# GNN of four pre-norm layers: edges with equal ends leave the relation gathers, and a rearranged second GCN pass

## The chip, the cores and the metric

The kernel runs on one core of a Trainium2 chip, in one launch. The metric is the device time of the launch in microseconds (us), as the median of three runs.

## The reference, cut to what matters

A graph of 3125 nodes with 256 features and 53125 edges: 25000 random pairs in both directions and one loop for each node, sorted by dst. Each of four layers adds its result to x.

```
src = concatenate([_s, _d, arange(3125)]); dst = concatenate([_d, _s, arange(3125)])   # sorted by dst
h = relu(layernorm(x)); x = x + sage(h)   # out = h @ Ws.T + segment_sum(w_e * h[src], dst) @ Wn.T; out / |out|
h = relu(layernorm(x)); x = x + gcn(h)    # twice: dinv * segment_sum((dinv * (h @ W))[src]) + b, a relu between; one more loop a node
h = relu(layernorm(x)); x = x + hops(h)   # twice: k = 0.5 * dinv * segment_sum(w_e * (dinv * k)[src]) + 0.5 * h; relu(k) @ W.T + b
h = relu(layernorm(x)); x = x + rgcn(h)   # two layers of:
    xt  = einsum('ni,rio->rno', h, W)                     # 8 relations, 256 x 256 each
    msg = relu(xt[edge_type, src] + b)
    h   = segment_sum(msg, dst)
```

What matters here is the last layer. An edge with src equal to dst, of type r, adds to node n the row relu(xt[r, n] + b) of n itself.

## The kernel before, in words

Nodes are padded to 25 tiles of 128. The edges come in order of dst as 416 chunks of 128, one edge on each partition (`edges`, fields src, dst, weight, type). `window(t)` (line 83) gives the chunks in which a tile's edges may lie: the expected place, with four standard deviations on each side. If an edge lies outside, a flag is set, and each engine branches to a general path under `If(irregular(...))`; otherwise the path of this case is taken.

The stages follow one another.

**Preparation** loads, transposes weights on TensorE and prepares the edge numbers. VectorE's `index_relations` (L1329) makes `idx_rel`, the row of the relation table that each edge reads.

**Sage** runs over 50 half tiles (`HALVES`), by a loop over i that is written out in the same order on TensorE, VectorE and ScalarE. VectorE makes one-hots of src and dst, TensorE makes of them the blocks of a dense 3200 x 3200 matrix of weights and one of counts (PSUM banks are evicted by VectorE and ScalarE in turn), and the blocks are stored in DRAM. In the same loop `permute` (L824, its matmuls at L831) regroups each tile's edges, with the one-hots `slot_hot` and `bucket_hot`, and two or more half tiles behind follow the products of the sage layer itself. Behind the loop stands the check that no edge was dropped. GpSimd does nothing in this stage.

**gcn1, gcn2, hop1, hop2** are dense passes (`DENSE`): `dense_visits` streams the dense matrix (that of counts in gcn, of weights in the hops), one tile of columns at a time, against the rows in SBUF. `static_tiles(visits, parts, ending)` (L414) writes out such a pass on one engine: for every tile first the visits, then the parts, each a pair of a lag in tiles and a function; `ending` is the order of the parts behind the last tile. In gcn2, TensorE's parts are the transpose of the rows of the tile before and then the product with W2, both with lag 1. On VectorE `gcn2_product` (lag 2: bias, product, layernorm, the table of hop1) stands before `gcn2_rows` (lag 1: adds three pieces of sums and scales). ScalarE copies the transposed rows and takes the root of the variance.

In hop2 the parts also hold the layernorm and the products of the first relation layer: four groups of two relations for each tile. VectorE's `relations` (L1365, the addition of the bias at L1371) evicts them, ScalarE takes the relu, and its queue stores them as `table_rel`.

**rel1 and rel2** are the two relation passes. In each one GpSimd issues an indirect DMA for each of the 416 chunks, which gathers 128 rows of 256 fp32 into a ring of 32 slots (`gathered`). A quad of four slots is given back by TensorE's semaphore `quad_free`. VectorE makes one-hots of dst for up to four chunks at a time (L1767, ring of 12). TensorE adds up a tile over its window with one visit for each chunk: two matmuls at L1021, for 600 visits in a pass. Behind each tile there is a `pe.drain()` (L1026). In rel1 the sums are then transposed and multiplied with the second weights (L762, 16 matmuls a tile), and VectorE and ScalarE make the second tables. In rel2 the sums are added to x and stored.

```
for c in range(CHUNKS):
    slot = c % GRING
    if c % QUAD == 0:
        pool.wait_ge(quad_free, pi * (QUADS - 1) + c // QUAD + 1)
    pool.indirect_dma_start(gathered[:, slot * D:(slot + 1) * D], None, tables[n], ...)
```

## Time and profile before

| | |
|---|---|
| median of three runs | 3143.49 us (3127.04 to 3161.36) |
| the profiled execution | 3128.11 us, its span 3126.3 us, mean granted TensorE clock 0.90 |
| TensorE matmuls (PE) | 2524.0 us busy (81%), 12757 |
| VectorE (DVE) | 1277.5 us (41%), 2758 |
| ScalarE (ACT) | 556.2 us (18%), 1692 |
| GpSimd (POOL) | 823.5 us (26%), 867, of which 804.3 us are the 832 gathers |
| DMA | 361.5 MB, 116 GB/s in the mean |
| chain that ended last | PE 62%, issue 19%, DVE 11%, others 2% or less each |

The profile is of one execution. PE is TensorE's matmuls and PEld its weight loads, which overlap them. "Busy" doesn't count register, branch, semaphore and DMA-issuing instructions. The mean clock of 0.90 is of full speed. The stages follow one another, so that a share of the span is a mean over stages with different limits; a stretch of time has to be read by itself.

### The profile page before, as it was taken

Reading aid. Unit: us, or ns where it says so; the run is one execution under the profiler, and the core shown is the slowest. Engines: PE = TensorE matmul, PEld = TensorE weight load, DVE = VectorE, ACT = ScalarE, POOL = GpSimd, SP = SyncE. Lnnn points to the kernel's source line nnn. Section 1 sums busy time; section 2 is a strip of 40 time slices with the busy share of each in tenths; the row PEclk is TensorE's granted clock in tenths of the full one; section 3 lists DMA queues with packets and bytes.
Section 4 is the critical chain, followed back from the end, with each engine's and each line's share of the span. In section 5 each row is a group of like instructions: output and inputs, shape, how many; then the busy total and the mean of one; then the engine's idle time right before and its main releaser. Section 6 shows DMA issues by size and latency. Waiting matters only on the chain.

```text
span 3126.3 us, 33591 instructions
## 1 busy us (share of the span) xinstructions
PE 2524.0 (81%) x12757; PEld 1927.6 (62%) x12758; DVE 1277.5 (41%) x2758; ACT 556.2 (18%) x1692; POOL 823.5 (26%) x867
## 2 busy tenths in 40 slices
PE   6699999999798899999999966787868845455546
PEld 4488888888554588887777734454545524344434
DVE  7778888786476611113333332232223212122111
ACT  1255555555100000001111110111111100000000
POOL 2000000000000000000000036565656456766665
PEclk9799999999899999999999987888888877777777
DMA  2022222222364344444444343343434333333332
GB/s 70 17 96 96 96 96 96 95 95 96 132 222 145 117 153 153 152 143 129 149 146 138 117 144 101 120 131 119 130 117 134 113 109 98 101 94 91 98 94 84
DMA packets 144213, 361.50 MB, mean 116 GB/s; under 512 B 21408, under 2 KB 85006, under 8 KB 144042
## 3 DMA queue, kind: packets, MB, share of 16 engines
q1 hardware_dynamic: 45940, 194.06, 17.9%
q0 software_dynamic: 39936, 109.11, 12.2%
q10 hardware_dynamic: 58166, 56.07, 5.2%
q8 instruction: 106, 1.74, 0.2%
q14 instruction: 65, 0.53, 0.1%
HBM read 242.08 MB, written 117.07 MB: 115 GB/s over the span
## 4 chain that ended last, share of the span: by engine, by line
PE 62%; issue 19%; DVE 11%; PEld 2%; ACT 2%; POOL 2%; another core or an unknown queue 1%; DMA 1%; PEldq 0%; DVEq 0%; ACTq 0%; SPq 0%; POOLq 0%
PE agg L942 21%; PE agg L1021 13%; PE y L762 11%; PE agg L842 5%; PE y L803 3%; PE prod L755 3%; PEld agg L1021 2%; POOL gathered L668 2%; DVE gathered L1457 1%; PE turn_ps L740 1%; ACT gathered L1125 1%; PE agg L831 1%; PE y L806 1%; DVE slot_hot L1434 1%
## 5 line engine op out<-in xcount | busy, mean ns | idle before, releaser
L668 POOL DMA_INDIRECT gathered<-table_rel,idx_rel x832 | 804.3, 967 | 2273.8 <-DMA table_rel<-t_sb 1848.2
L1021 PE MATMUL agg<-gathered,stream 128*128 128x256 f32 x2400 | 615.0, 413 | 371.5 <-issue 346.3
L1021 PEld LDWEIGHTS agg<-gathered,stream 128*128 128x128 f32 x2400 | 494.7, 208 | 496.0 <-issue 423.9
L942 PE MATMUL agg<-t_sb,stream 128*128 128x256 f32 (+1 forms) x1875 | 380.5, 365 | 8.1 <-DMA stream<-counts_dense 8.1
L942 PE MATMUL agg<-gathered,stream 128*128 128x256 f32 (+1 forms) x1875 | 379.4, 361 | 0.1
L942 PEld LDWEIGHTS agg<-t_sb,stream 128*128 128x128 f32 (+1 forms) x1875 | 301.2, 161 | 83.3 <-issue 10.9
L942 PEld LDWEIGHTS agg<-gathered,stream 128*128 128x128 f32 (+1 forms) x1875 | 298.6, 159 | 73.3 <-issue 0.4
L842 PE MATMUL agg<-h_sb,stream 128*128 128x257 f32 x1250 | 336.2, 393 | 0.0
L1066 ACT COPY turned<-turn_ps 128x256 f32<-128x256 f32 (+2 forms) x100 | 40.3, 403 | 1329.6 <-PE turn_ps L740 1140.0
L803 PE MATMUL y<-gathered,relw 128*128 128x128 f32 x1300 | 237.9, 291 | 24.4 <-ACT t_sb L1142 17.9
L803 PEld LDWEIGHTS y<-gathered,relw 128*128 128x128 f32 x1300 | 220.1, 193 | 50.6 <-ACT t_sb L1142 23.4
L1767 DVE SCALAR_TENSOR_TENSOR stream<-iota,tilebase,edges 128x512 f32<-128x512 f32 (+1 forms) x316 | 206.9, 719 | 104.9 <-remote 59.7
L842 PEld LDWEIGHTS agg<-h_sb,stream 128*128 128x128 f32 x1250 | 215.7, 192 | 21.4
L1371 DVE TENSOR_TENSOR y_sb<-y,relb_sb 128x512 f32<-128x512 f32 x176 | 120.7, 692 | 220.2 <-DMA table_rel<-y_sb 96.4
L1125 ACT ACTIVATE gathered<-gathered,recs 128x128 f32<-128x128 f32 x650 | 195.4, 394 | 67.8 <-DVE gathered L1457 67.8
L762 PE MATMUL y<-relw,turned 128*128 128x512 f32 x400 | 194.5, 642 | 13.8 <-ACT turned L1066 10.1
L1722 DVE TENSOR_TENSOR x_sb<-agg,x_sb 128x256 f32<-128x256 f32 x25 | 10.6, 425 | 443.0 <-PEq L1026 360.2
L762 PE MATMUL y<-relw,normed_t 128*128 128x512 f32 x400 | 175.9, 593 | 0.5 <-ACT normed_t L1072 0.5
L762 PEld LDWEIGHTS y<-relw,turned 128*128 128x128 f32 x400 | 80.0, 206 | 114.6 <-issue 99.6
L806 PE MATMUL y<-gathered,relw 128*128 128x128 bf16 x650 | 144.5, 222 | 0.0
L762 PEld LDWEIGHTS y<-relw,normed_t 128*128 128x128 f32 x400 | 74.1, 190 | 84.5 <-issue 83.7
L1084 ACT ACTIVATE y_sb<-y_sb 128x512 f32<-128x512 f32 x176 | 110.6, 628 | 60.7 <-ACT y_sb L1084 46.0
(186 smaller groups left out, 1943.6 us busy)
## 6 DMA issues: line engine op xcount, KB each, us to landing
table_rel<-y_sb ACTq DMA_DIRECT2D x176, 256.0 KB
stream<-weights_dense SPq DMA_DIRECT2D x50, 832.0 KB, 4.4
stream<-counts_dense SPq DMA_DIRECT2D x50, 800.0 KB, 4.4
stream<-weights_dense SPq DMA_DIRECT2D x50, 768.0 KB, 4.3
weights_dense<-stream SPq DMA_DIRECT2D x25, 832.0 KB, 3.4
weights_dense<-stream SPq DMA_DIRECT2D x25, 768.0 KB, 3.2
gathered<-table_rel,idx_rel POOLq DMA_INDIRECT x832
counts_dense<-t_sb SPq DMA_DIRECT2D x25, 416.0 KB, 4.0
```

Source lines behind the costliest of these rows:

```text
L668: pool.indirect_dma_start(gathered[:, slot * D:(slot + 1) * D], None, tables[n], bass.IndirectOffsetOnAxis(ap=idx_rel[:, c:c + 1], axis=0) ...
L755: mm = pe.matmul(to, rows_t[:, k, :], w, start=(k == 0), stop=(k == len(blocks) - 1))
L762: mm = pe.matmul(y_ps[g][:], rows_t[:, k, :], relw[:, k, 2 * g:2 * g + 2, :], start=(k == 0), stop=(k == KB - 1))
L803: pe.matmul(bank[:, k * D:k * D + P], src_hot[:, h % 2, at_, :], pair_hot[:, h % 2, at_, 0, :], start=first, stop=True, skip_group_check=True)
L806: mm = pe.matmul(bank[:, k * D + P:(k + 1) * D], upper(src_hot[:, h % 2, at_, :]), upper(pair_hot[:, h % 2, at_, 1, :]), start=False, stop ...
L842: mm = pe.matmul(sums("sage", t)[:, 0:D + 1], stream[:, t % 2, s * P:(s + 1) * P], table("sage", s), start=False, stop=s == TILES - 1, ski ...
L942: mm = pe.matmul(sums(n, t)[:, 0:width], of[:, s * P:(s + 1) * P], table(n, s), start=s == 0, stop=n in ("hop1", "hop2") and s == TILES - ...
L1021: mm = pe.matmul(agg[t % 2][:, 0:D], rel_hot[:, hot % HOT_RING, c - first, :], gathered[:, slot * D:(slot + 1) * D], start=c == lo, stop=c ...
L1084: nc.scalar.activation(pair, pair, ACT.Relu).then_inc(S[n, "y_in_sbuf"], 1)
L1125: last = nc.scalar.activation(pair_hot[:, h % 2, j, 0, :], pair_hot[:, h % 2, j, 1, :], ACT.Copy, scale=recs[:, t % RECS, 2, c:c + 1])
L1371: nc.vector.tensor_tensor(rows[:, 2 * g:2 * g + 2, :], y_ps[g][:], relb_sb[:], ALU.add).then_inc(S[n, "y_added"], 1)
L1767: nc.vector.scalar_tensor_tensor(rel_hot[:, hot % HOT_RING, 0:end - first, :], iota[:].unsqueeze(1).broadcast_to([P, end - first, P]), til ...
```

## The change

*Own edges leave the gathers.* VectorE marks the edges whose src equals dst. A scan over them, with two matmuls on TensorE, gives each own edge and each other edge a new place; this is done by `own_passed`, `new_places` and `new_rows`, behind the first three half tiles of sage. In the stage of sage GpSimd scatters the 416 chunks of edge records (16 bytes on each partition) into `near_dram` (`move_near`): first the other edges, in order, as RC = 392 chunks, then the own ones, 25 chunks. The array was filled with pads by two stores on SP's queue. After the last `permute` it is loaded into the space of `slot_hot` and `bucket_hot` as `near`. Behind the last half tile VectorE checks the places (`check_near`) and makes `idx_rel` for the 392 chunks.

The relation passes then gather 392 chunks each, with the narrower windows of `near_window` (568 visits in a pass).

*Own edges are added by count.* In hop1 VectorE makes one-hots of the own edges' dst and type (`own_onehots`), TensorE counts them with 49 matmuls of 8 columns (`count_own`), and the counts are copied to `c_self` (a node by 8 relations). `own_rows` adds, for each tile, the 8 table rows in SBUF times their counts: for the first relation layer in hop2 (lag 5, into ht), for the second in rel1 (lag 3, into xt). `rel1_rows` adds ht to the sums.

*gcn2 is rearranged.* TensorE's product has lag 2 and stands before the transpose (lag 1). On VectorE the rows stand first, and the product has lag 3. The last two steps of the norm and the scaling into hop1's table move from VectorE to ScalarE (`gcn2_table`, lag 3).

```diff
+    OTHERS = E - N
+    RC = -(-OTHERS // (P * QUAD)) * QUAD
+    RQ = RC // QUAD
+    RS = TILES
+    RT = RC + RS
...
+    def near_window(t):
+        def spread(k):
+            part = min(1.0, k * P / N)
+            return MARGIN * math.sqrt(OTHERS * part * (1.0 - part))
+
+        first, last = OTHERS * t * P / N - spread(t), OTHERS * min(N, (t + 1) * P) / N + spread(t + 1)
+        hi = RC if t == TILES - 1 else min(RC, (int(last) // P + 2) // 2 * 2)
+        return max(0, int(first) // P // 2 * 2), hi
...
+            sp.wait_ge(s_const, 13)
+            for lo, hi in PAD_PARTS:
+                sp.dma_start(near_dram[0:RT * P].rearrange("(p c) f -> p (c f)", p=P)[:, lo * 4:hi * 4],
+                             pads[:, 0:(hi - lo) * 4]).then_inc(s_next, 16)
...
+            def move_near():
+                pool.wait_ge(s_hot, RANKED // 2 + 1)
+                nc.gpsimd.iota(number_e, pattern=[[P, CHUNKS]], base=0, channel_multiplier=1,
+                               allow_small_or_imprecise_dtypes=True).then_inc(s_const, 1)
+                pool.wait_ge(s_next, 16 * 4)
+                pool.wait_ge(s_idx, 1)
+                for c in range(CHUNKS):
+                    pool.indirect_dma_start(near_dram, bass.IndirectOffsetOnAxis(ap=idx_rel[:, c:c + 1], axis=0),
+                                            edges[:, c, :], None).then_inc(s_sorted, 16)
+                pool.wait_ge(s_sorted, 16 * CHUNKS)
+                pool.wait_ge(permuted, TILES)
+                pool.dma_start(work[:, 0:RT * 4], near_dram[0:RT * P].rearrange("(p c) f -> p (c f)", p=P)
+                               ).then_inc(s_srt, 16)
...
+            def gathers(chunks):
+                for pi, n in enumerate(RELS):
+                    for g in range(REL // 2):
+                        pool.wait_ge(pair_stored[g], 16 * TILES * (pi + 1) + 1)
+                    for c in range(chunks):
+                        slot = (pi * chunks + c) % GRING
+                        if c % QUAD == 0:
+                            pool.wait_ge(quad_free, pi * (chunks // QUAD - 1) + c // QUAD + 1)
+                        pool.indirect_dma_start(
+                            gathered[:, slot * D:(slot + 1) * D], None, tables[n],
+                            bass.IndirectOffsetOnAxis(ap=idx_rel[:, c:c + 1], axis=0)
+                        ).then_inc(s_scat[slot // QUAD], 16)
+
+            pool.wait_ge(s_idx, 2)
+            with pool.If(irregular(pool) > 0):
+                gathers(CHUNKS)
+            with pool.Else():
+                gathers(RC)
...
+            pe.wait_ge(s_hot, RANKED // 2 + 1)
+            pe.matmul(own_before, lower_b[:], own_b, start=True, stop=True)
+            pe.matmul(own_total, ones_b[:], own_b, start=True, stop=True).then_inc(s_ranked, 1)
...
+            def count_own(t, b):
+                if t == 6:
+                    pe.wait_ge(s_hot, RANKED // 2 + 2)
+                    for to in range(TILES):
+                        for k in range(2):
+                            if to + k < RS:
+                                mm = pe.matmul(own_counts[:, to * REL:(to + 1) * REL], own_hot[k][:, to + k, :],
+                                               own_type[:, to + k, :], start=to == 0 and k == 0, stop=True,
+                                               skip_group_check=True)
+                    mm.then_inc(s_ranked, 1)
...
-                     "gcn2": [(1, lambda t, b: turn("gcn2", halves[0:1], t)),
-                              (1, lambda t, b: rows_product("gcn2", t, [w2_sb[:]]))],
-                     "hop1": [],
+                     "gcn2": [(2, lambda t, b: rows_product("gcn2", t, [w2_sb[:]])),
+                              (1, lambda t, b: turn("gcn2", halves[0:1], t))],
+                     "hop1": [(1, count_own)],
...
+            act.wait_ge(s_next, 16 * 4)
...
+            def gcn2_table(t, b):
+                n = "gcn2"
+                root(n, t)
+                act.wait_ge(s_rstd, 2 * (len(NORMED) + t + 1))
+                nc.scalar.activation(ht(t), xt(t), ACT.Relu, scale=small[:, 0, 3:4], bias=small[:, 0, 4:5]
+                                     ).then_inc(s_scaled, 1)
+                act.wait_ge(s_scaled, TILES + t + 1)
+                nc.scalar.activation(table("hop1", t), ht(t), ACT.Copy, scale=dinv[:, t, 1:2]
+                                     ).then_inc(S[n, "table_ready"], 1)
+
             parts = {
-                "gcn2": [(2, lambda t, b: root("gcn2", t)), (1, lambda t, b: copy_turned("gcn2", 1, t))],
+                "gcn2": [(3, gcn2_table), (1, lambda t, b: copy_turned("gcn2", 1, t))],
...
+            nc.vector.tensor_tensor(own_b, edges[:, :, 0], edges[:, :, 1], ALU.is_equal).then_inc(s_hot, 1)
+
+            def own_passed():
...
+                prep(nc.vector.tensor_copy(mixed, own_total))
+                prep(nc.vector.tensor_tensor_scan(passed_own, mixed, mixed, 0.0, ALU.add, ALU.max))
+                prep(nc.vector.tensor_tensor(rank, passed_own, mixed, ALU.subtract))
+                prep(nc.vector.tensor_tensor(rank, rank, own_before, ALU.add))
+                dve.sem_inc(s_carry, 1)
+
+            def new_places():
+                dve.wait_ge(s_const, 14)
+                prep(nc.vector.scalar_tensor_tensor(mixed, rank, 2.0, number_e, ALU.mult, ALU.subtract))
+                prep(nc.vector.scalar_tensor_tensor(mixed, mixed, float(RC * P), own_b, ALU.add, ALU.mult))
+                prep(nc.vector.tensor_tensor(rank, number_e, rank, ALU.subtract))
+                prep(nc.vector.tensor_tensor(rank, rank, mixed, ALU.add))
+
+            def new_rows():
+                place, lane = passed_own.bitcast(I32), mixed.bitcast(I32)
+                prep(nc.vector.tensor_copy(place, rank))
+                prep(nc.vector.tensor_scalar(lane, place, P - 1, None, ALU.bitwise_and))
+                prep(nc.vector.tensor_scalar(place, place, TSHIFT, None, ALU.logical_shift_right))
+                nc.vector.scalar_tensor_tensor(idx_rel[:], lane, float(RT), place, ALU.mult, ALU.add
+                                               ).then_inc(s_idx, 1)
+
+            def check_near():
+                dve.wait_ge(s_srt, 16)
+                dve.wait_ge(s_const, 14 + len(FIRST_RUNS) + len(END_RUNS) + 2)
+                prep(nc.vector.tensor_tensor(near_in, near[:, :, 1], near_first, ALU.is_ge))
+                prep(nc.vector.tensor_tensor(near_under, near[:, :, 1], near_end, ALU.is_lt))
+                prep(nc.vector.tensor_tensor(near_in, near_in, near_under, ALU.mult))
+                prep(nc.vector.tensor_reduce(drops[:, 3:4], near_in, AXX, ALU.add))
+                nc.vector.scalar_tensor_tensor(idx_rel[:, 0:RC], near[:, 0:RC, 3], float(NPAD), near[:, 0:RC, 0],
+                                               ALU.mult, ALU.add).then_inc(s_idx, 1)
...
+            placing = (own_passed, new_places, new_rows)
...
+                if i < len(placing):
+                    placing[i]()
+                if i == 2 * TILES - 1:
+                    check_near()
...
-                norm_rows(n, step, t, xt(t), ht(t))
-                step(nc.vector.tensor_scalar(table("hop1", t), ht(t), d(t, 1), None, ALU.mult))
-                dve.sem_inc(S[n, "table_ready"], 1)
+                dve.wait_ge(S[n, "std_ready"], t + 1)
+                if t:
+                    dve.wait_ge(S[n, "table_ready"], t)
+                nc.vector.reciprocal(small[:, 0, 3:4], small[:, 0, 2:3]).then_inc(s_rstd, 1)
+                dve.wait_ge(s_rstd, 2 * (len(NORMED) + t) + 1)
+                nc.vector.scalar_tensor_tensor(small[:, 0, 4:5], small[:, 0, 0:1], -1.0, small[:, 0, 3:4],
+                                               ALU.mult, ALU.mult).then_inc(s_rstd, 1)
...
+            def own_onehots(t, b):
+                if t == 2:
+                    step(nc.vector.tensor_tensor(own_at[0], near[:, RC:RT, 1], tilebase[:, 0:RS], ALU.subtract))
+                    step(nc.vector.tensor_scalar(own_at[1], own_at[0], float(P), None, ALU.add))
+                    step(nc.vector.tensor_tensor(own_type, near[:, RC:RT, 3:4].broadcast_to([P, RS, REL]),
+                                                 iota[:, 0:REL].unsqueeze(1).broadcast_to([P, RS, REL]),
+                                                 ALU.is_equal))
+                    for hot, at in zip(own_hot, own_at):
+                        step(nc.vector.tensor_tensor(hot, iota[:].unsqueeze(1).broadcast_to([P, RS, P]),
+                                                     at.unsqueeze(2).broadcast_to([P, RS, P]), ALU.is_equal))
+                    dve.sem_inc(s_hot, 1)
+                if t == 10:
+                    dve.wait_ge(s_ranked, RANKED + 2)
+                    step(nc.vector.tensor_copy(c_self.rearrange("p t r -> p (t r)"), own_counts))
+
+            def own_rows(n, t):
+                rows, _ = relation_rows(n, t)
+                to = ht(t) if n == "hop2" else xt(t)
+                dve.wait_ge(S[n, "y_in_sbuf"], (t + 1) * (REL // 2))
+                for r in range(REL):
+                    if r == 0 and n == "hop2":
+                        step(nc.vector.tensor_scalar(to, rows[:, r, :], c_self[:, t, r:r + 1], None, ALU.mult))
+                    else:
+                        step(nc.vector.scalar_tensor_tensor(to, rows[:, r, :], c_self[:, t, r:r + 1], to,
+                                                            ALU.mult, ALU.add))
+
+            def rel1_rows(t, b, own=False):
...
+                if own:
+                    step(nc.vector.tensor_tensor(post[:, 0:D], agg[b][:, 0:D], ht(t), ALU.add))
+                else:
+                    step(nc.vector.tensor_copy(post[:, 0:D], agg[b][:, 0:D]))
...
-            static_tiles(None, [(2, gcn2_product), (1, gcn2_rows)],
-                         [(1, gcn2_rows), (2, gcn2_product), (1, gcn2_product)])
-            static_tiles(None, [(1, hop1_rows)])
+            static_tiles(None, [(1, gcn2_rows), (3, gcn2_product)])
+            static_tiles(None, [(1, hop1_rows), (1, own_onehots)])
...
+            static_tiles(None, [(1, hop2_rows), (5, own1), (4, rel), (2, hop2_product)],
+                         [(1, hop2_rows), (5, own1), (4, rel), (2, hop2_product), (4, own1), (3, rel), (1, hop2_product),
+                          (2, rel), (1, rel), (3, own1), (2, own1), (1, own1)])
...
+                static_tiles(tile_onehots("rel1"),
+                             [(1, lambda t, b: rel1_rows(t, b, own=True)), (3, own2),
+                              (2, lambda t, b: relations("rel1", t))],
+                             [(1, lambda t, b: rel1_rows(t, b, own=True)), (3, own2),
+                              (2, lambda t, b: relations("rel1", t)), (1, lambda t, b: relations("rel1", t)),
+                              (2, own2), (1, own2)])
+                static_tiles(tile_onehots("rel2"), after["rel2"])
```

Not shown are the buffers, two more matrices of limits that `check_near` compares with (set by 52 memsets and two iotas on GpSimd, behind the load of `near`), and the waits of the general path, which count the scatters too.

## Rows read from the trace of the kernel before

**Rows 1.** Busy time by stage; the columns are named in the first line.
```profile
core 0: us, PE busy (x) PEld busy (x) DVE busy (x) ACT busy (x) POOL busy (x), PEclk, DMA share, GB/s
116.00:817.00 701.00, 639.18 (x4902) 575.47 (x4902) 530.74 (x1017) 371.75 (x1309) 0.00 (x0) 0.96 0.22 89
...
936.00:1086.00 150.00, 126.98 (x699) 72.17 (x698) 93.10 (x292) 13.59 (x49) 0.00 (x0) 0.99 0.40 137
1086.00:1368.00 282.00, 282.00 (x1297) 247.79 (x1296) 41.74 (x109) 0.29 (x1) 0.00 (x0) 0.99 0.47 149
1368.00:1838.00 470.00, 465.21 (x1806) 332.37 (x1804) 154.17 (x350) 83.93 (x175) 0.00 (x0) 1.00 0.41 134
1838.00:2508.00 670.00, 487.99 (x1650) 321.40 (x1650) 180.79 (x284) 69.22 (x124) 402.66 (x416) 0.84 0.41 124
2508.00:3126.00 618.00, 330.09 (x1200) 259.11 (x1200) 114.47 (x184) 0.63 (x1) 401.64 (x416) 0.73 0.33 95
```

**Rows 2.** Groups by line: busy us, mean ns | idle before, releasers; 1838:2508, then 2508:3126.
```profile
L668 POOL DMA_INDIRECT gathered<-table_rel,idx_rel x416 | 402.7, 968 | 2038.8 <-DMA table_rel<-t_sb 1809.1 <-issue 118.3 <-PE agg L1021 85.1
L1021 PE MATMUL agg<-gathered,stream 128*128 128x256 f32 x1200 | 284.9, 393 | 87.7 <-issue 87.0
L762 PE MATMUL y<-relw,turned 128*128 128x512 f32 x400 | 194.5, 642 | 13.8 <-ACT turned L1066 10.1 <-issue 3.7
...
L668 POOL DMA_INDIRECT gathered<-table_rel,idx_rel x416 | 401.6, 965 | 235.0 <-issue 119.4 <-PE agg L1021 41.9 <-DMA table_rel<-t_sb 39.1
L1021 PE MATMUL agg<-gathered,stream 128*128 128x256 f32 x1200 | 330.1, 433 | 283.8 <-issue 259.2 <-DMA gathered<-table_rel,idx_rel 24.0
```

**Rows 3.** GpSimd's timeline in the first pass: start us, us, instruction [idle before].
```profile
1894.80 0.94 POOL L668 DMA_INDIRECT gathered<-table_rel,idx_rel  x1 [0.30 <-issue]
1904.67 0.94 POOL L668 DMA_INDIRECT gathered<-table_rel,idx_rel  x1 [8.93 <-PE agg L1021]
...
2088.21 1.16 POOL L668 DMA_INDIRECT gathered<-table_rel,idx_rel  x1 [0.30 <-issue]
2089.67 1.02 POOL L668 DMA_INDIRECT gathered<-table_rel,idx_rel  x1 [0.30 <-issue]
```

**Rows 4.** The chain of waits, 2500:2600: start us, us, what.
```profile
2542.06 20.47 issue
```

**Rows 5.** Groups by line, whole span.
```profile
L1684 DVE SCALAR_TENSOR_TENSOR post<-post,hdinv,h_sb 128x256 f32<-128x256 f32 x50 | 24.2, 485 | 4.6
L820 PE MATMUL agg<-ones_b,gathered 128*128 128x1 bf16 x650 | 23.3, 163 | 15.3 <-DVEq L1446 13.3 <-ACTq L1098 2.0
L1055 ACT ACTIVATE h_sb<-x_sb,shift_all,rstd_all 128x256 f32<-128x256 f32 x25 | 12.6, 588 | 1.4 <-DVE shift_all L1243 1.4
L1349 DVE RECIPROCAL small<-small 128x1 f32<-128x1 f32 x75 | 12.1, 162 | 245.4 <-ACT small L1076 245.4
L1330 DVE SCALAR_TENSOR_TENSOR idx_rel<-edges 128x416 uint32<-128x416 f32 x1 | 0.9, 894 | 0.1
```

**Rows 6.** VectorE's timeline of a tile in the first pass.
```profile
2098.11 0.69 DVE L1371 TENSOR_TENSOR y_sb<-y,relb_sb 128x512 f32<-128x512 f32 x1 [4.24 <-issue]
```

**Rows 7.** The timeline of a tile in gcn2, 1035.5:1043.
```profile
1036.13 0.29 DVE L1630 COPY post<-agg 128x128 f32<-128x128 f32 x1 [0.22 <-DVE t_sb L1672]
...
1037.62 0.33 PE L740 MATMUL turn_ps<-ident,post 128*128 128x128 f32 x1 [0.51 <-DVEq L1662]
...
1038.31 0.70 PE L755 MATMUL prod<-w_sb,turned 128*128 128x256 f32 x2 [0.35 <-ACT turned L1066]
1038.84 4.23 PE L942 MATMUL agg<-gathered,stream 128*128 128x384 bf16 x25
...
1042.25 0.29 DVE L1630 COPY post<-agg 128x128 f32<-128x128 f32 x1 [0.22 <-DVE t_sb L1672]
```

**Rows 8.** Busy time in the middle of sage.
```profile
400.00:500.00 100.00, 95.50 (x754) 86.38 (x752) 83.20 (x156) 58.32 (x207) 0.00 (x0) 1.00 0.22 88
```

**Rows 9.** One line: durations min/median/max ns, first and last start us.
```profile
L831 PE MATMUL agg<-y_sb,slot_hot x600: 229/230/329, 121.1 to 738.7; 128*128 128x130 bf16 x150
```

**Rows 10.** The gathers, as in rows 9.
```profile
L668 POOL DMA_INDIRECT gathered<-table_rel,idx_rel x832: 940/946/1482, 1840.3 to 3108.3; - x167
```

More of the change, by code:

```diff
@@ L117, in last_tile, with tiles_at, runs @@
     def last_tile(quad):
-        return max(t for t in range(TILES) if window(t)[0] < (quad + 1) * QUAD and window(t)[1] > quad * QUAD)
+        return max(t for t in range(TILES)
+                   if near_window(t)[0] < (quad + 1) * QUAD and near_window(t)[1] > quad * QUAD)
+    def tiles_at(c):
+        return [t for t in range(TILES) if near_window(t)[0] <= c < near_window(t)[1]]
+    def runs(of):
+        values = [float(P * of(tiles_at(c))) for c in range(RC)]
+        starts = [c for c in range(RC) if c == 0 or values[c] != values[c - 1]]
+        return [(a, b, values[a]) for a, b in zip(starts, starts[1:] + [RC])]
+    FIRST_RUNS, END_RUNS = runs(min), runs(lambda tiles: max(tiles) + 1)
+    PAD_PARTS = ((0, RT - RT // 2), (RT - RT // 2, RT))
+    PADS = RT - RT // 2
     DENSE = ["gcn1", "gcn2", "hop1", "hop2"]
@@ L139, in build_gnn @@
         sorted_dram = dram("edges_sorted", (CHUNKS * P, 4))
+        near_dram = dram("edges_near", (RT * P + CHUNKS + 1, 4))
         w_dram = dram("weights_dense", (NPAD, NPAD))
@@ L209, in build_gnn @@
         LANE = TILES * P
+        pads = t_sb[:, 5264:5264 + PADS * 4]
+        passed_own, rank, number_e, mixed = (t_sb[:, 3072 + k * CHUNKS:3072 + (k + 1) * CHUNKS] for k in range(4))
+        own_b = t_sb[:, 2848:2848 + CHUNKS // 2].bitcast(BF16)
+        spare = y_sb[:, 1:, :].rearrange("p r d -> p (r d)")
+        near_first, near_end, near_in, near_under = (spare[:, k * RT:(k + 1) * RT] for k in range(4))
+        own_hot = [gathered[:, TILES * D:TILES * D + RS * P // 2].bitcast(BF16).rearrange("p (c d) -> p c d", d=P),
+                   y_sb[:].rearrange("p r d -> p (r d)")[:, 0:RS * P // 2].bitcast(BF16).rearrange(
+                       "p (c d) -> p c d", d=P)]
+        c_self = recs[:].rearrange("p k f s -> p (k f s)")[:, 0:TILES * REL].rearrange("p (t r) -> p t r", r=REL)
+        own_at = [post2n[:, k * 32:k * 32 + RS] for k in range(2)]
+        own_type = post2n[:, 64:64 + RS * REL // 2].bitcast(BF16).rearrange("p (c r) -> p c r", r=REL)
         rel_hot = stream[:].rearrange("p k d -> p (k d)")[:, 0:HOT_RING * HOT_WIDE * P].rearrange(
@@ L474, in irregular @@
         def irregular(eng):
-            return eng.value_load(flag[0:1, 0:1], min_val=0, max_val=2 * CHUNKS * P)
+            return eng.value_load(flag[0:1, 0:1], min_val=0, max_val=3 * CHUNKS * P)
         def dense(of, t, part):
@@ L1549, in _ @@
             dve.wait_ge(s_dropmm, 1)
-            nc.vector.tensor_scalar(flag[:], drops_ps, float(E), None, ALU.add).then_inc(s_flag, 1)
+            nc.vector.tensor_scalar(flag[:], drops_ps, float(2 * E), None, ALU.add).then_inc(s_flag, 1)
             dve.wait_ge(s_flag, 1)
@@ L1769, in visits @@
                                                        tilebase[:, t:t + 1],
-                                                       edges[:, first:end, 1:2].broadcast_to([P, end - first, P]),
+                                                       near[:, first:end, 1:2].broadcast_to([P, end - first, P]),
                                                        ALU.add, ALU.is_equal).then_inc(onehot_ready, 1)
```

67 lines of the change are left out of this document (35 added, 32 removed).

## The prediction

> **What bounds the kernel now.** I read the windows by stage first [rows 1]. The 3126 us fall into the sage stage (701 us), gcn1, gcn2 (150 us), hop1 (282 us), hop2 with the first relation tables (470 us) and two relation passes (670 and 618 us). Up to hop2 TensorE is busy 91 to 100% of each stage except gcn2, where it is busy 127 of 150 us. In the two passes it is busy 488 and 330 us, its clock falls to 0.84 and 0.73, and GpSimd works for the first time: 416 gathers each.
>
> The groups by line say what a pass is made of [rows 2]. GpSimd: 403 us in gathers, 118 us in the 0.30 us between two of them, 85 us waiting for TensorE to free a quad of the ring, and 26 us of other waits; the second pass 402, 119, 42 and 35 us. So a gather costs (403 + 118) / 416 = 1.253 us, and a pass is 521 us of gathers, 77 to 111 us of a full ring, and the ends. [rows 3] show one: 44 gathers are out, then 8.9 us of nothing. The ring fills because TensorE stands still: its idle time before the aggregating matmuls is 87 us and 259 us, of kind "issue". The chain of waits has pieces of it as long as 20 us [rows 4], in which gathers go on and nothing else runs. I have no cause for them; they are a property of the passes that I carry over.
>
> **The change, part by part.** Times are against this profiled execution, 3128.1 us (span 3126.3). The median of the three runs is 15.4 us above it, so I add that at the end.
>
> *Fewer gathers.* 53125 edges, less one loop for each of 3125 nodes, leave 50000, less or more some pairs that are equal by chance (25000/3125 = 8 pairs expected, so 16 edges): 392 chunks in place of 416. Windows shrink from 600 to 568 chunk visits a pass, worked out from both window functions. If GpSimd alone sets a pass, 24 x 1.253 x 2 = 60 us go. If TensorE alone does, 32 visits of 2 matmuls at 285/600 and 330/600 us a visit go: 15 + 18 = 33 us. If all of both passes but the ends shrinks with the gathers, the 632 and 598 us (521 + 85 + 26 and 521 + 42 + 35) lose 24/416: 71 us. A pass is a chain of gathers with the ring's stalls on top, so I take 62, with 33 and 75 as ends.
>
> *The loops by count, in the passes.* own_rows is 8 operations on 128x256 from SBUF at 485 ns [rows 5] with a wait each, 4.2 us a tile on VectorE. In the first pass VectorE is busy 181 of 670 us, and right where the new work stands, between rel1_rows and the additions of y, it is idle, 4.24 us in the tile shown [rows 6]: hidden, and if that gap were gone, TensorE's relation product of 7.8 us (195/25) would still cover it. It has a side cost: a gather that runs beside such a two-input operation takes 1.16 or 1.02 us, not 0.94 [rows 3], so 105 us of them at 6% is +5 us. In hop2 VectorE is busy 154 of 470 us; 4.2 us more per tile of 19 us lie under the dense matmuls, because VectorE waits there for ScalarE's root (most of the 245 us before its reciprocals [rows 5]). Only the end of hop2 has no cover: four relation products of some 8 us each wait for the additions of the tile before, which now stand behind own_rows once or twice: +4 us, bounds 0 and 8. The three that come last (12.6 us) run while the second weights load.
>
> *Second gcn pass.* A tile takes 1042.25 - 1036.13 = 6.12 us [rows 7]. TensorE needs 4.23 us for the sums, 1038.84 - 1038.31 = 0.53 for the product's two matmuls and about a quarter of that for the transpose, 4.9 in all; the rest is a loop: its transpose waits for VectorE's rows, which stand behind VectorE's norm of the tile before, which waits for the product. The change puts the rows first on VectorE, the product two tiles back, its norm three back, and gives two 256-wide operations to ScalarE. VectorE, busy 93/25 = 3.7 us a tile now, gives three 256-wide operations for a tiny one, which leaves room for its waits; ScalarE, busy 0.5 us a tile, gets two of 12.6/25 = 0.5 us [rows 5]. Both stay below TensorE's 4.9. So 24 x 1.2 = 29 us go. The tail up to hop1 stays, since the last product waits for ScalarE either way. If VectorE's and ScalarE's handovers made 5.5 us a tile, 15 us would go: bounds 15 and 29.
>
> *hop1.* Two one-hot tables of 3200 elements on VectorE, which is busy 42 of 282 us: hidden (8 us once, in a tile of 11 us). TensorE has no free time at all there: 49 products of 8 columns. Nearest is the one-column product [rows 5]: (23.3 + 15.3) / 650 = 0.06 us. +3 to +5 us, I take 4.
>
> *Prep and sage.* New: 416 scatters of 16 bytes a partition on GpSimd, which was idle; 12 operations of 416 columns on VectorE at the head of sage (0.4 to 0.9 us each, 0.89 for the one that the profile has [rows 5]), 5 at the end; two fills of near_dram on SP's queue before the weights, two small matmuls. VectorE is 83% busy and TensorE 96% in mid-sage [rows 8], so VectorE's 8 us at the head mostly count: +7. On SP the three groups of weight loads stand behind the fills, and on ScalarE the first weigh; both are needed only near the end of the 116 us before sage: +1. The reload of near and 52 memsets on GpSimd come after the last permutation at 739 us [rows 9] and take some 10 us, with check_near at about 785 us: free if the scatters are done.
> When are they? new_rows stands at the third half tile. A half tile lasts 13 us (701/50 less the tail), so they start at about 739 - 43 x 13 = 178 us. At 1.02 + 0.30 us, the price of a gather beside a busy VectorE, 416 take 549 us: done at 727. They may then cost VectorE some time in return, which no row excludes: I take +4, bounds 0 and 40. Sage in all +12.
>
> **Sum**: -62 + 5 - 29 + 4 + 4 + 12 = -66. 3128 - 66 = 3062, and with the 15 us of the median 3077; I say 3075. With all ends good 3128 - 75 - 29 + 3 = 3027 and with all bad 3128 - 33 + 8 - 15 + 8 + 5 + 48 = 3149, each before the 15 us. Its own range is 3040 to 3120. A run of this kernel cannot tell under 1% (31 us; the three shown spread over 34), so faster means below 3112.
>
> **Rivals.**
> *The scatters come late (slower).* Everything behind check_near waits for GpSimd. It has (785 - 10 - 178) / 416 = 1.43 us for each; from there on each 0.1 us costs 42 us, and 1.59 us eats the whole 66. The longest gather of the profile is 1.48 us [rows 10]; with its 0.30 at every scatter they end at 918, check_near slips by 143 us, and the time is 3077 + 143 = 3220. For it: VectorE is three times as busy in sage as in the passes. Against it: the median gather is 0.946 and few are above 1.1. 10%.
> The Trainium skill's page "SBUF — State Buffer", section "SBUF: two separate sides", has a rule that speaks for this rival: while VectorE runs a two-port operation, such as an fp32 copy within SBUF, GpSimd is locked out and can't write its descriptors. The same page's section on bandwidth pools gives about 620 ns for such a DMA alone and 3100 ns beside a copy; by that, as an estimate, all 416 could take up to 1290 us. By the rule the trace agrees weakly: the passes hold no such copies, only the two-input operations beside which a gather grew by 8 to 20%.
> *TensorE stands still in sage too.* The pieces of 20 us appear only where GpSimd issues. The ring's stalls are (85 + 26 + 42 + 35) / 832 = 0.23 us a gather. If 416 scatters cost sage as much, +94 us: 3170. Against it: the 400 products of the tables in the first pass, under the same gathers, take 195 us with 14 us of idle time, near those of hop2; only the matmuls that read the gathered rows stand still. 10%.
> *The passes are bound by TensorE, not the gathers.* Then 33 us go, not 62: 3106. For it: in the first pass TensorE's 488 us plus its idle 87 are near the whole pass. 12%.
> *The change does not do what it says*: an edge outside its narrower window, or over 3200 own edges, would raise the flag and the general path would run, for far more than 1000 us. The windows keep four standard deviations and the own slots 75 to spare over 3125, with 16 needed. Under 1%.
>
> **The numbers.** Forecast 67%, late scatters 10%, stalled sage 10%, TensorE-bound passes 12%. The likeliest gives 3075. To 3035 and 3145 it holds the forecast with its bounds, the third rival and a milder form of the first two; what is left out is about 2 in 10. Faster by over 1%: nine tenths of the forecast and most of the third rival, a little of the others: 0.75. Within 1%: 0.13. Slower by over 1%: 0.12.
>
> **What would show it.** 784 gathers, with the same 1.25 us from one to the next; each pass 25 to 40 us shorter; gcn2 at about 121 us with 4.9 us a tile; the last scatter before 740 us and no VectorE wait at check_near; hop1 at 286; hop2 within 5 us of before. I am wrong if the sage stage grows by more than 30 us, if gathers number 832, if a pass keeps its 618 or 670 us, or if gcn2's tile stays above 5.5 us.

## The result and the profile after

The changed kernel takes 3297.5 us in the median of ten runs (3180.8 to 3556.1), against 3142.5 us before (3114.8 to 3169.9): slower by 4.9% in the medians. The ratio of 1.022 (95% interval 1.015 to 1.029) is made only from the runs within 1.5% of the fastest, and as this kernel's own times scatter by 12%, most of its runs are worse than that. Both numbers say slower; the interval of the ratio leaves open only whether by more than 2%. The forecast was 3075 us, and faster. The profiled execution took 3349.4 us, its span 3347.5.

First the busy time by stage, with the stages' new borders, to be laid beside [rows 1].

```profile
core 0: us, PE busy (x) PEld busy (x) DVE busy (x) ACT busy (x) POOL busy (x), PEclk, DMA share, GB/s
116.00:1111.00 995.00, 706.33 (x4902) 605.49 (x4902) 542.68 (x1033) 372.45 (x1309) 513.76 (x469) 0.83 0.17 64
1231.00:1351.00 120.00, 115.37 (x699) 73.29 (x698) 71.43 (x243) 36.63 (x95) 0.00 (x0) 0.99 0.51 172
1351.00:1633.00 282.00, 282.00 (x1340) 247.92 (x1339) 49.05 (x114) 2.51 (x5) 0.00 (x0) 0.99 0.46 147
1633.00:2112.00 479.00, 468.80 (x1812) 334.18 (x1811) 233.23 (x530) 84.05 (x175) 0.00 (x0) 1.00 0.40 133
2112.00:2755.00 643.00, 470.10 (x1586) 306.36 (x1586) 267.44 (x474) 69.32 (x124) 382.36 (x392) 0.85 0.41 124
2755.00:3347.00 592.00, 297.67 (x1136) 239.09 (x1136) 115.11 (x186) 0.63 (x1) 380.33 (x392) 0.75 0.32 93
```

Sage takes 995 us where it took 701, with the same 4902 matmuls. gcn1 is 1 us longer, gcn2 30 us shorter, hop1 the same, hop2 9 us longer, the passes are 27 and 26 us shorter. One stage has lost 294 us, and the others together have won 73.

Where in sage? The next rows are 50-us slices of that stage.

```profile
600.00:650.00 50.00, 34.12 (x196) 27.01 (x195) 22.23 (x42) 14.55 (x51) 39.34 (x35) 0.74 0.15 51
650.00:700.00 50.00, 10.04 (x24) 5.62 (x23) 0.28 (x2) 0.00 (x0) 38.13 (x40) 0.50 0.03 2
700.00:750.00 50.00, 6.67 (x16) 3.77 (x16) 0.00 (x0) 0.65 (x2) 35.79 (x38) 0.50 0.02 2
...
850.00:900.00 50.00, 48.45 (x386) 43.94 (x385) 40.00 (x76) 26.73 (x96) 0.00 (x0) 1.00 0.25 99
```

From 650 to 750 us TensorE does 40 matmuls, where after the last scatter it does 386 in 50 us. VectorE and ScalarE have almost nothing to do, GpSimd alone goes on. Counted by matmuls done, the changed kernel is 98 us behind the kernel before at 600 us already, in stretches that are slowed but not stopped, and loses most of the rest from 634 to 836 us. The scatters' own line has the last start at 821.3 us. TensorE starts again with it and, after 14 us of waiting for VectorE, is at full pace from 836 us on:

```profile
L698 POOL DMA_INDIRECT edges_near<-edges,idx_rel x416: 955/962/4407, 177.4 to 821.3; - x139
```

The timeline of the bad stretch (start us, us, instruction, idle before; PEld is the weight load):

```profile
657.41 0.59 PE L923 MATMUL agg<-h_sb,stream 128*128 128x257 f32 x1 [1.14 <-issue]
657.54 0.96 POOL L698 DMA_INDIRECT edges_near<-edges,idx_rel  x1 [0.30 <-issue]
658.11 0.29 PEld L923 LDWEIGHTS agg<-h_sb,stream 128*128 128x128 f32 x1 [1.11 <-issue]
658.81 0.96 POOL L698 DMA_INDIRECT edges_near<-edges,idx_rel  x1 [0.30 <-issue]
658.81 0.59 PE L923 MATMUL agg<-h_sb,stream 128*128 128x257 f32 x1 [0.81 <-issue]
659.50 0.29 PEld L923 LDWEIGHTS agg<-h_sb,stream 128*128 128x128 f32 x1 [1.11 <-issue]
```

TensorE's four instructions here, two matmuls and two weight loads, wait for nothing that the profile shows ("issue"). They start 0.70 us apart, one at a time, where weight load and matmul together otherwise take 0.38. Elsewhere in the stretch most starts lie 1.40 us apart, and three times nothing starts for over 21 us, like the 20 us of [rows 4], but in a stage that had no indirect transfer before.

### The profile page after: what moved, and what is told of

Its sections match the earlier page's. It is cut to its first block, busy times and chain, and to the rows that moved or that the text cites. A ratio compares the mean times of both kernels' runs of the same rounds, so it can differ in the third digit from the quotient of the medians.

```text
span 3347.5 us, 34346 instructions
## 1 busy us (share of the span) xinstructions
PE 2532.7 (76%) x12680; PEld 1926.4 (58%) x12681; DVE 1443.8 (43%) x3104; ACT 582.4 (17%) x1742; POOL 1297.6 (39%) x1291
## 4 chain that ended last, share of the span: by engine, by line
PE 53%; issue 20%; DVE 10%; another core or an unknown queue 5%; PEld 4%; PEldq 4%; ACT 3%; POOL 1%; DMA 0%; ACTq 0%; DVEq 0%; SPq 0%; POOLq 0%
PE agg L1025 22%; PE y L843 9%; PE agg L1115 6%; PE agg L923 5%; PEld agg L1115 4%; PEldq L1120 4%; PE y L884 3%; PE prod L836 3%; DVE gathered L1594 1%; ACT gathered L1219 1%; DVE stream L1949 1%; POOL gathered L740 1%; PE y L887 1%; DVE y_sb L1561 1%
## 5 line engine op out<-in xcount | busy, mean ns | idle before, releaser
L740 POOL DMA_INDIRECT gathered<-table_rel,idx_rel x784 | 762.7, 973 | 1535.0 <-DMA table_rel<-t_sb 1115.3
L1115 PE MATMUL agg<-gathered,stream 128*128 128x256 f32 x2272 | 561.8, 405 | 359.4 <-issue 305.5
L1115 PEld LDWEIGHTS agg<-gathered,stream 128*128 128x128 f32 x2272 | 458.6, 204 | 464.6 <-issue 388.5
L698 POOL DMA_INDIRECT edges_near<-edges,idx_rel x416 | 510.5, 1227 | 198.0 <-issue 134.4
L923 PE MATMUL agg<-h_sb,stream 128*128 128x257 f32 x1250 | 357.6, 408 | 37.7 <-issue 37.3
L884 PE MATMUL y<-gathered,relw 128*128 128x128 f32 x1300 | 257.5, 306 | 161.9 <-issue 113.1
L884 PEld LDWEIGHTS y<-gathered,relw 128*128 128x128 f32 x1300 | 230.6, 203 | 209.5 <-issue 126.8
L1949 DVE SCALAR_TENSOR_TENSOR stream<-iota,tilebase,work 128x512 f32<-128x512 f32 (+1 forms) x288 | 192.8, 739 | 14.9 <-issue 10.2
L1622 DVE COPY stream<-y 128x256 f32<-128x256 f32 (+1 forms) x108 | 44.6, 413 | 352.6 <-issue 163.8
L1235 ACT COPY stream<-y 128x256 f32<-128x256 f32 (+1 forms) x217 | 78.3, 361 | 500.0 <-PE y L887 250.1
```

What stands on the lines that cost most here:

```text
L698: pool.indirect_dma_start(near_dram, bass.IndirectOffsetOnAxis(ap=idx_rel[:, c:c + 1], axis=0), edges[:, c, :], None).then_inc(s_sorted, 16)
L884: pe.matmul(bank[:, k * D:k * D + P], src_hot[:, h % 2, at_, :], pair_hot[:, h % 2, at_, 0, :], start=first, stop=True, skip_group_check=True)
L923: mm = pe.matmul(sums("sage", t)[:, 0:D + 1], stream[:, t % 2, s * P:(s + 1) * P], table("sage", s), start=False, stop=s == TILES - 1, ski ...
L1115: mm = pe.matmul(agg[t % 2][:, 0:D], rel_hot[:, hot % HOT_RING, c - first, :], gathered[:, slot * D:(slot + 1) * D], start=c == lo, stop=c ...
L1949: nc.vector.scalar_tensor_tensor(rel_hot[:, hot % HOT_RING, 0:end - first, :], iota[:].unsqueeze(1).broadcast_to([P, end - first, P]), til ...
```

## The experiments

Two questions: do the scatters alone turn the change, and what about them holds TensorE? "Beside" means that the 416 scatters write the edge records into an array which nobody reads; the row numbers of the gathers are then made behind hop2. Each time stands against the kernel before as measured along with it (medians 3136 to 3141 us).

**One part at a time.** gcn2_only is the kernel before with the changed second GCN pass.

> The kernel before with the second GCN pass rearranged and nothing else. In the changed kernel's profile that pass runs at 4.70 us a tile against 5.95 before (first to last sum matmul), 31 us less over 25 tiles. If that gain is the pass's own, this kernel is 28 to 32 us faster than before (about 1.0%). The rival, that it is only work put off into hop1 or hop2, expects a difference of less than 10 us and the later stages longer by what gcn2 is shorter.

Measured: 3110.3 us, 30 us less, ratio 0.990 (0.985 to 0.995). The pass runs at 4.70 us a tile by the same count, and hop1 takes the 272 us that it took, from its first sum matmul to that of hop2. The gain is the pass's own.

no_scatters is the changed kernel without them:

```diff
-                for c in range(CHUNKS):
-                    pool.indirect_dma_start(near_dram, ...)
-                pool.wait_ge(s_sorted, 16 * CHUNKS)
```

> The changed kernel without its 416 scatters: SyncE stores the edges as they are into the array that is loaded back, and the check of places adds nothing. So the relation passes gather 392 chunks of the edges in their old order and the own slots hold the last 25 chunks; the output is another, all other work is that of the change. Theory 1, the scatters alone turn the change: this kernel is where the prediction put it without its sage term for GpSimd, 60 to 85 us faster than before, with a sage stage of about 705 to 715 us. Theory 2, the added operations, the reload and the check cost something too: the stage stays above 730 us.

Measured: 3034.2 us, ratio 0.970 (0.965 to 0.975): 107 us faster than before, above the 60 to 85 us of theory 1. Sage takes 705 us. All else in the change is a gain, larger than was forecast, and the scatters alone turn it.

**The scatters without the change.** Added to the kernel before, on GpSimd:

```diff
+            pool.wait_ge(built, 14)
+            for c in range(CHUNKS):
+                pool.indirect_dma_start(aside_dram, ...idx_rel[:, c:c + 1]..., edges[:, c, :], None)
```

> The kernel before with 416 scatters of the edge records (16 bytes a partition) on GpSimd from the third half tile of sage on, into an array that nobody reads; nothing else waits for them before the relation passes, and the row numbers are a plain count. No new places, no reload, no check, no added work on VectorE or TensorE in sage. Theory 1, the stream of indirect DMAs itself makes TensorE stand still: sage grows by 100 to 400 us, other executions differ among themselves by as much, and TensorE's starts in the bad stretches lie 0.70 or 1.40 us apart as in the changed kernel. Theory 2, the waits that the change hangs into sage (places, reload, check) cost the time: sage grows by less than 15 us.

Measured: 3575.0 us (3523 to 3651), 435 us slower. Theory 1 holds: gcn1 starts 399 us later in the profiled execution, TensorE's starts in the bad stretch lie 0.70 or, mostly, 1.40 us apart, and the four runs differ by 128 us.

busy_alone has iotas in their place, `nc.gpsimd.iota(stage_rec[:], ...)` 1248 times.

> The kernel before with 1248 small iotas on GpSimd in sage, each waited for, so that GpSimd is busy there but issues no DMA. Theory 1a, it is the DMAs that hold TensorE: no change in sage (under 10 us). Theory 1b, GpSimd's work in SBUF beside VectorE is what costs: sage grows by tens of us, with VectorE's operations longer.

Measured: 3142.2 us, ratio 1.000 (0.997 to 1.004). That GpSimd is busy with such work costs nothing.

sp_stores has the same bytes issued by SyncE, `sp.dma_start(aside_dram[:, c * 4:(c + 1) * 4], edges[:, c, :])`.

> The kernel before with the same 416 transfers of 16 bytes a partition into DRAM, issued by SyncE behind the stores of each half tile and not by GpSimd. Theory 1a, it is GpSimd's way of issuing that holds TensorE: under 15 us. Theory 1b, it is the small packets to DRAM, whoever issues them: tens to hundreds of us, as with the scatters.

Measured: 3152.3 us, ratio 1.004 (1.001 to 1.007). In sage hardly anything is lost (gcn1 starts 2 us later); where the other 9 us of the median arise was not followed up.

pool_direct has the same line, issued by GpSimd.

> The kernel before with the same 416 transfers issued by GpSimd as plain stores, with no row numbers. If any DMA that GpSimd issues holds TensorE, the time is near that of the scatters alone (3575 us); if it is the gathering and scattering by row numbers, it is within 20 us of before.

Measured: 3141.4 us, ratio 1.000 (0.996 to 1.004). The line of these transfers; then the busy time from 165 to 800 us, of this kernel first and of scatters_alone below it:

```profile
L644 POOL DMA_DIRECT2D edges_aside<-edges x416: 537/537/776, 168.6 to 401.1; - x139
```
```profile
165.00:800.00 635.00, 605.90 (x4717) 547.88 (x4715) 489.17 (x938) 350.94 (x1240) 220.52 (x416) 0.99 0.27 97
```
```profile
165.00:800.00 635.00, 288.12 (x1744) 228.79 (x1744) 187.84 (x343) 130.94 (x458) 467.16 (x416) 0.67 0.11 37
```

The queue, the packets (53248 on GpSimd's queue in either kernel), the bytes and the addresses written are the same, and the plain ones even follow each other faster, one in 0.56 us. They are all out by 402 us; up to there TensorE does 1799 matmuls, where it does 1788 in the kernel before and 1289 beside the scatters. Over the whole stretch it does 4717 and 1744. So what holds it is neither GpSimd's queue nor small packets, but the issue of transfers by row numbers; what in that issue does it, no run shows. The granted clock shows the same from its side: 0.67 against 0.99.

**In the dense passes.** scatters_late has the scatters begin when sage is over.

> The kernel before with the same 416 scatters beside it, but begun when sage is over, so that they lie in gcn1, gcn2 and hop1 (TensorE busy there too, 85 to 100%). Theory 1c, what a scatter holds is the start of TensorE's instructions; the dense passes have few and long ones (a third to a half as many starts in 100 us as sage), so they are touched less: under 60 us slower than before. Theory 1d, the hold is by time, whatever TensorE does: 150 us and more, as in sage.

Measured: 3671.4 us, 530 us slower; theory 1c was wrong, and so was its premise: gcn1 has 571 matmuls in 100 us, sage 699. Here are 580 us of it, from 820 us on:

```profile
820.00:1400.00 580.00, 105.45 (x275) 29.36 (x275) 27.43 (x99) 0.00 (x0) 418.55 (x417) 0.51 0.08 20
```

TensorE does 275 matmuls in 580 us; before, it does 643 in the 110 us from 820 on. gcn1 takes 641 us in place of 108, which is 533 us for 416 scatters, 1.28 us for each: TensorE hardly moves for as long as they last.

**In the relation passes.** direct_gathers:

```diff
-                    pool.indirect_dma_start(gathered[...], None, tables[n], ...idx_rel[:, c:c + 1]...)
+                    at = c * 7 * P % (REL * NPAD - P)
+                    pool.dma_start(gathered[...], tables[n][at:at + P])
```

> The kernel before, but in the relation passes GpSimd loads each slot of the ring with 128 neighbouring rows of the table by a plain DMA, with no row numbers; the sums are of other rows, bytes and packets in SBUF are the same size. In the passes of before TensorE's drains behind a tile lasted up to 20 us and more after the last matmul, 307 us in both passes. If the gathers by row numbers hold it, these drains fall under 4 us each, and the passes are those of TensorE's work (some 500 and 350 us); if it is the traffic into the ring, the drains stay.

Measured: 2617.5 us in one run, 524 us less. The sums of both passes (busy, mean ns | idle before, releasers), beside [rows 2]:

```profile
L1020 PE MATMUL agg<-gathered,stream 128*128 128x256 f32 x2400 | 533.5, 382 | 43.4 <-DVE stream L1766 28.5 <-DMA gathered<-table_rel 8.2 <-issue 6.7
```

TensorE's idle time of kind "issue" before the sums falls from 87 + 259 us to 6.7, and no drain behind a tile lasts over 4.1 us, where before some lasted over 30. Packets and bytes on GpSimd's queue are the same in number (39936, 109.11 MB). So the pieces of 20 us that the prediction carried over without a cause are in all likelihood the same hold; that the rows now lie side by side in DRAM is a second difference, which this run doesn't separate. It is a bound and no version to use, since the rows are not those of the edges.

**How a hold ends.** paced is the changed kernel, scatters_paced the kernel before with scatters beside it, each with

```diff
+                if c % QUAD == 0:
+                    pool.wait_ge(built, 14 + int(c * 0.72))
```

> The changed kernel, but before each fourth scatter GpSimd waits until TensorE has built so many blocks (14 groups and 0.72 more for each scatter), so that the scatters go on only while TensorE goes on. Theory 1, TensorE is held for as long as GpSimd issues without a pause: each bad stretch ends after at most four scatters (5 us), the time comes down from a median of 3297 to 3070 to 3130 us, and the runs lie close together. Theory 2, scatters cost TensorE the same each, whenever they are issued: no gain, 3200 us and more.

> The kernel before with the same 416 scatters beside it as in the run of scatters alone, but paced by TensorE's blocks as in the paced changed kernel. The paced changed kernel had a first dense pass that began 145 us later than before. Theory 1, that is a toll of each scatter (0.3 us or so) in which TensorE starts nothing, besides the long stretches: this kernel is 90 to 150 us slower than before. Theory 2, in the paced changed kernel it was mostly the pace, the reload and the check: under 50 us.

Measured: 3178.4 us (3164 to 3187), ratio 1.012 (1.005 to 1.020), and 3303.6 us (3280 to 3318), ratio 1.052 (1.046 to 1.058). The long stretches and the scatter of the times are gone, but paced misses both of its theories (3070 to 3130, 3200 and more), and scatters_paced still loses 162 us, 0.39 us a scatter.

The expectations took it that GpSimd would pause after every four. Its waits in scatters_paced (us in total, times, longest) say otherwise:

```profile
POOL edges_aside L647 <- PE y L816: 196.8, 22, 133.5
```

The longest is the one before the first scatter; 21 are left, 63 us together, for 104 groups of four. Between them up to 46 scatters go out in a row, 75 us long (56 and 93 us in paced). The pace asked for too little: by the times of spread below, 0.72 of TensorE's groups is some 1.4 us (an estimate), while a scatter takes GpSimd 1.33 + 0.30 us here. So GpSimd waits only when TensorE has fallen behind, and that wait ends the hold.

scatters_rests waits after every eight for the transfers, `if c % 8 == 0 and c: pool.wait_ge(s_sorted, 16 * c)`.

> The kernel before with the 416 scatters beside it, where after each eight GpSimd waits until all are landed. If the hold on TensorE is broken by any pause of GpSimd, each burst of 10 us costs a little and this kernel stands near the paced one (3304 us) or below; if a pause has to wait for TensorE and not for the transfers, it is as slow as the scatters alone (3575 us).

Measured: 3213.7 us in one run, 77 us slower. Pauses that know nothing of TensorE help as well, and here no row is longer than eight scatters (18 us).

quarter_of_scatters:

> The kernel before with every fourth of the scatters, 104 of them, each waiting for TensorE's blocks, so one in some 5.6 us of sage. The paced 416 made the kernel 162 us slower (3303.6 against 3141.1 us), 0.39 us for each. If a scatter has a toll of its own, this one costs a quarter, 30 to 50 us. If TensorE is held only when one scatter follows the other without a pause, it costs under 12 us.

Measured: 3136.0 us, ratio 0.998 (0.995 to 1.002). A scatter has no toll of its own, so the 0.39 us above are the price of the rows without a pause.

**Spread thinly.** spread_alone and spread have

```diff
+            for c in range(248):
+                pool.wait_ge(built, 14 + int(c * 1.25))
+                pool.indirect_dma_start(...)
+            # the flag's branch; then the other 168
+                pool.wait_ge(half_free if half_ else sum_ready, at + half_)
+                pool.indirect_dma_start(...)
```

> The kernel before with the same 416 scatters beside it, spread thinly: 248 in sage, each waiting for 1.25 more of TensorE's block groups (about one in 2.5 us), and 168 from the start of gcn1 to the 20th tile of hop1, each behind a half tile of the sums (0.8 in gcn1 and gcn2, 2.25 in hop1). 104 of them cost nothing (3136 against 3141 us), 416 without a pause cost 434 us in sage and 530 in the dense passes. If a pause of about the length of a scatter is enough to let TensorE go on, this kernel is within 25 us of before. If a pause must be longer, it lies in between, 50 us and more.

> The changed kernel with its scatters spread in this way. The reload, the row numbers and the own one-hots move to tile 22 of hop1, the own counts to its end. The check of the places and its 52 memsets are left out, so that edges outside their narrower windows would go unnoticed. If the pause lets TensorE go on, it gives nearly what the changed kernel without any scatter gave, 3034 us: 3040 to 3070, faster than both kernels. If not, 3100 us and more.

Measured: 3138.1 us, ratio 1.001 (0.997 to 1.005), and 3041.8 us (3017 to 3071), ratio 0.967 (0.962 to 0.973). 416 scatters cost nothing when one goes out in 2.5 us in the mean (in rows of one to five mostly), and the change so arranged is 3.3% faster than the kernel before and 8% below the changed one's median. Sage in the profile of spread:

```profile
116.00:821.00 705.00, 639.79 (x4902) 574.99 (x4902) 539.62 (x1031) 371.80 (x1309) 361.74 (x248) 0.96 0.23 89
```

What spread leaves out, the check of places, would need its own way back for the relation passes; that version was not built.

## Why the prediction was wrong, step by step

All steps in us, each from the profiled execution against the one of before. Borders are the first sum matmul of a dense stage, the first gather and the end.

| step | forecast | changed kernel | without scatters |
|---|---|---|---|
| start to gcn1 (prep and sage) | +12 | +294.5 | +4.4 |
| gcn1 | 0 | +0.8 | +0.7 |
| gcn2 to hop1's start | -29 | -29.9 | -29.9 |
| hop1 | +4 | +1.0 | +0.9 |
| hop2 to the first gather | +4 | +7.2 | +7.3 |
| both passes | -57 | -52.4 | -86.1 |
| sum | -66 | +221.2 | -102.7 |

The measured 3297.5 us lie far above the range of 3040 to 3120. *The step that failed* is the term for the scatters' cost inside sage's +12: "They may then cost VectorE some time in return", +4 us, bounds 0 and 40. They cost TensorE, and not VectorE: the stage up to gcn1 grows by 294.5 us, against 4.4 with the scatters away, so 290 us in this execution stand where the sum has 4. The rows were there. The prediction had seen that TensorE stands still for 20 us only where GpSimd gathers [rows 2, 4], and called it a property of the passes. It comes with the instruction that the change was about to put into the stage that TensorE bounds.

*A second term of the same step was too small*: the scatters' own pace. The sum has 1.02 + 0.30 us each, done at 727 us. They began at 177.4, near the forecast 178, but took 1.23 + 0.30 us in the mean, and the last started at 821.3.

*The rival "TensorE stands still in sage too"* had the right mechanism, a tenth of the chance, and the wrong price. It took the ring's stalls, 0.23 us a gather. But with a full ring GpSimd waits itself, and by the runs with pauses that is what ends a hold; in sage nobody stops it. Back to back a scatter costs 0.96 us in sage (gcn1 starts 399 us later with the scatters alone) and 1.28 in gcn1. Its counter-argument, that only the matmuls that read the gathered rows stand still, fails twice. gcn1's sums read no gathered rows and were stopped almost entirely. And in the first pass of before the 50 transposes, which read none either, stand idle for 80 us without a shown cause:

```profile
L740 PE MATMUL turn_ps<-ident,post 128*128 128x128 f32 x50 | 12.6, 339 | 81.9 <-issue 80.2
```

Why the products at L762 are spared is open.

*The rival "late scatters"* didn't happen as told: at the end of sage GpSimd waited 212 us for TensorE's last permutation, not VectorE for GpSimd. But its price was near. Beside a VectorE that keeps its pace, the 248 scatters of spread take 361.74 / 248 = 1.46 us each, 17 of them over 3 us; with the 0.30 between two that is above the 1.43 which it called decisive. At 1.76 us each, an estimate from these figures, all 416 would end at 910 us, 135 us after the 775 that the rival allows: even without the hold they would have come late. By the Trainium skill, page "SBUF — State Buffer", section "SBUF: two separate sides", GpSimd can't write descriptors while VectorE runs a two-port operation. By that rule the trace agrees in part: a third of the scatters beside a busy VectorE are longer than 1.5 us, and 2 of 129 in the stretch from 650 to 821 us, where VectorE rests. The 3100 ns that the Trainium skill's same page gives for such a DMA beside a copy, in its section on bandwidth pools, are reached only by some of those 17, the longest with 4.41 us.

*The gathers*: 784, and (382.4 + 112.0) / 392 = 1.26 us from one to the next, as forecast. The first pass:

```profile
L740 POOL DMA_INDIRECT gathered<-table_rel,idx_rel x392 | 382.4, 975 | 1299.1 <-DMA table_rel<-t_sb 1075.9 <-issue 112.0 <-PE agg L1115 77.8
```

From the first gather to the end, the eleven profiles with 832 gathers take 1276 to 1316 us (mean 1295), the four with 784 take 1200 to 1234 (mean 1218). The gain is 77 us, where the sum had 57 (62 less a side cost of 5) and an upper end of 75. With passes of one kind up to 40 us apart, four profiles can't decide between 62 and "everything shrinks with the gathers" (71), but the bound by TensorE (33 us) is refuted. That the 52 us of the first profile came close to 57 is chance. Why the passes differ among themselves is not shown.

*gcn2*: 29 forecast, 29.9 measured. Two successive transposes of the profile after are 4.77 us apart (4.9 was forecast), and none waits:

```profile
1287.55 0.27 PE L821 MATMUL turn_ps<-ident,post 128*128 128x128 f32 x1
...
1292.32 0.27 PE L821 MATMUL turn_ps<-ident,post 128*128 128x128 f32 x1
```

*hop1, hop2, prep*: 1 where 4 was taken, 7 within bounds 0 and 8, and 4.4 for the whole head with the scatters away, where 8 was taken. None of them matters. In the prediction's own figures, "all ends good" leaves out the 8 us of prep and sage that it holds certain (3035, not 3027), and a gather of 1.16 us is 23% above 0.94, not 20: neither moves the forecast.

## What to carry to other kernels

An instruction's worst effect can lie on an engine that neither runs it nor waits for it. When a change brings an operation into a new stage, look in the old one for idle time of every engine beside it, above all time that no semaphore explains, and price it for a stage in which nothing makes the issuing engine pause. If GpSimd must issue many indirect transfers beside TensorE, leave about as much pause as transfer between them: tie each to TensorE's progress, over as many stages as there are, instead of sending them in one row. Then look in GpSimd's timeline whether it does pause: a condition that TensorE has always met already holds nothing back.

## What the runs showed of the hardware

While GpSimd issues indirect transfers back to back (one in 1.27 us), TensorE falls, sometimes for 200 us and more, into starting one instruction in 0.70 us or in a multiple of it, and at 1.2 GHz (clock 0.50). 416 such transfers cost 435 us in sage and 530 in gcn1; with rests after each eight 77 us, with few pauses and rows of up to 46 without one 162; 416 spread to one in 2.5 us, or 104 to one in 6, nothing; 416 plain transfers of the same bytes on the same queue, one in 0.56 us, nothing. Open is what TensorE lacks in such a stretch, and what sets whether and when a stretch begins.
